# Edge features of a gated graph layer split one layer earlier and kept in device memory; third part of a three-way split taken whole by VectorE

### What is the reference?

```python
# message layer, edge features of 256
e   = relu(edge_attr_256 @ We1 + be1) @ We2 + be2
msg = relu(x[src] + e)
h   = (1 + eps) * x + segment_sum(msg, dst)
x   = layernorm(x + relu(h @ Wn1 + bn1) @ Wn2 + bn2)
# gated layer, edge features of 64
ei   = concat(x[src], edge_attr_64)
core = relu(ei @ W1 + b1) @ W2 + b2
gate = sigmoid(ei @ Wg + bg)
y    = layernorm(segment_sum(gate * core, dst) + x) * gamma + beta
out  = layernorm(x + y)
```

### What does the change do?

- In the message layer SyncE also loads the 64 edge features of each block, its first 256 edges on partitions 0 to 63 and its last 256 on partitions 64 to 127. ScalarE makes the high part, GpSimd the low part, and SyncE stores both in a table `eparts` in device memory.
- In the gated layer one load for each block brings high and low part, one under the other, straight into `xh`. ScalarE's copy and GpSimd's subtraction of that layer are gone. The matmul of the low part becomes high part (64 rows) times low weights, and the first one runs both halves against the high weights.
- VectorE makes `low` of the gated layer for the whole block in one instruction, one step later and after the product `m1` of the first pair of the next block; GpSimd's quarter is gone. `rf` and the gate's sum are also one instruction for each block; two PSUM banks become one tensor of 1024 for that.

```diff
@@ syncE
+            def load_attr(b, half, q):
+                if at_least(b, 2):
+                    sp.wait_ge(e_lo, b - 1)
+                w = tiles_of(b) * P // 2
+                for h in range(2):
+                    sp.dma_start(er[h * DE:(h + 1) * DE, q, 0:w], eaT[:, bass.ds(b * BLK + h * w, w)]).then_inc(e_loaded[q], 16)
+            def store_attr(b, half, q):
+                sp.wait_ge(e_lo, b + 1)
+                w = tiles_of(b) * P // 2
+                for h in range(2):
+                    sp.dma_start(eparts[:, :, bass.ds(b * BLK + h * w, w)].rearrange("n f e -> f n e"),
+                                 ex[h * DE:(h + 1) * DE, q, :, 0:w].bitcast(F32)).then_inc(e_stored[q], 16)
+            def step0(b, half, q):
+                if inside(b):
+                    load0(b, half, q)
+                if inside(b - 2):
+                    load_attr(b - 2, half - 1, q)
+                if inside(b - 4):
+                    store_attr(b - 4, half - 2, q)
             def load1(b, half, q):
                 if at_least(b, 2):
-                    sp.wait_ge(L[1]["lo_done"], b - 1)
+                    sp.wait_ge(L[1]["u_mm"], 2 * (b - 1))
+                    sp.wait_ge(L[1]["h_mm"], KD * (b - 1))
...
-                sp.dma_start(raw[0:DE, q, 0, 0:tiles_of(b) * P], eaT[:, bass.ds(b * BLK, tiles_of(b) * P)]).then_inc(loaded[1][q], 16)
-                sp.dma_start(raw[DE:P, q, 0, 0:tiles_of(b) * P], eaT[:, bass.ds(b * BLK, tiles_of(b) * P)]).then_inc(loaded[1][q], 16)
+                e = tiles_of(b) * P
+                sp.dma_start(xh[:, q, 0, 0:e].bitcast(F32), eparts.rearrange("n f e -> (n f) e")[:, bass.ds(b * BLK, e)]).then_inc(loaded[1][q], 16)
@@ gpsimd
+            def attr_lo(b, q):
+                pool.wait_ge(e_hi, b + 1)
+                w = tiles_of(b) * P // 2
+                nc.gpsimd.tensor_tensor(ex[:, q, 1, 0:w], er[:, q, 0:w], ex[:, q, 0, 0:w].bitcast(F32),
+                                        ALU.subtract).then_inc(e_lo, 1)
             def step0(b, half, q):
                 gather(0, b, half, q, xtab, D)
+                attr_lo(b, q)
...
             def step1(b, half, q):
-                if not isinstance(b, int) or b + 1 < NBLK:
-                    gather(1, b + 1, half + (q == 1), 1 - q, ptab, 2 * D)
-                if inside(b - 2):
-                    part2_last(b - 2, q)
-                if not isinstance(b, int) or b + 1 < NBLK:
-                    lo(1, b + 1, 1 - q, 1)
+                gather(1, b + 1, half + (q == 1), 1 - q, ptab, 2 * D)
@@ scalar
+            def attr_hi(b, half, q):
+                act.wait_ge(e_loaded[q], 32 * (half + 1))
+                if at_least(b, 2):
+                    act.wait_ge(e_stored[q], 32 * half)
+                w = tiles_of(b) * P // 2
+                nc.scalar.activation(ex[:, q, 0, 0:w], er[:, q, 0:w], ACT.Copy).then_inc(e_hi, 1)
@@ tensor (th_mm; u_mm likewise)
-                    for n, v in enumerate((xh, xl)):
-                        mm = nc.tensor.matmul(bank[k][:, 0:e], wp[:, k * P:(k + 1) * P], v[:, q, 0, 0:e],
-                                              start=False, stop=(n == 1), skip_group_check=True)
+                    nc.tensor.matmul(bank[k][:, 0:e], wp_hi[:, k * P:(k + 1) * P], xh[:, q, 0, 0:e],
+                                     start=False, stop=False, skip_group_check=True)
+                    mm = nc.tensor.matmul(bank[k][:, 0:e], wp[0:DE, k * P:(k + 1) * P], xh[0:DE, q, 0, 0:e],
+                                          start=False, stop=True, skip_group_check=True)
@@ vector, the gated layer
+            def gate_sum(b, half, q):
+                dve.wait_ge(L[1]["u_mm"], 2 * b + pairs_of(b))
+                dve.wait_ge(gathered[1][q], all_gathered(b, half))
+                nt = tiles_of(b)
+                nc.vector.tensor_tensor(gate[:, q, 0:nt, :], u_banks[:, 0:nt * D].rearrange("p (t d) -> p t d", t=nt),
+                                        xg[:, q, 0:nt, D:2 * D], ALU.add).then_inc(L[1]["gate_in"], 1)
+            def rest1(b, q):
+                dve.wait_ge(L[1]["m_done"], 2 * b + pairs_of(b))
+                m = mf[:, q, 0:tiles_of(b), :]
+                nc.vector.tensor_tensor(rf[:, q, 0:tiles_of(b), :], m, upper(m), ALU.subtract).then_inc(L[1]["rest_done"], 1)
+            def low1(b, q):
+                dve.wait_ge(L[1]["rest_done"], b + 1)
+                r = rf[:, q, 0:tiles_of(b), :]
+                nc.vector.tensor_tensor(low[:, q, 0:tiles_of(b), :], r, upper(r), ALU.subtract).then_inc(L[1]["mp2_done"], 1)
                 def step(b, half, q):
                     if inside(b):
                         rl(b, q, 0)
-                    if inside(b - 2) and pairs_of(b - 2) == 2:
-                        part2(1, b - 2, q, 1)
-                    if inside(b):
                         rl(b, q, 1)
-                        gate_sum(b, half, q, 0)
-                        if pairs_of(b) == 2:
-                            gate_sum(b, half, q, 1)
+                        gate_sum(b, half, q)
                     if inside(b - 1):
                         m1(b - 1, 1 - q, 0)
-                        if pairs_of(b - 1) == 2:
-                            m1(b - 1, 1 - q, 1)
-                        if not gen:
-                            one_hot(1, b - 1, 1 - q, gen)
-                        rest(1, b - 1, 1 - q, 0)
+                    if inside(b - 2):
+                        low1(b - 2, q)
+                    if inside(b - 1) and not gen:
+                        one_hot(1, b - 1, 1 - q, gen)
                     if inside(b - 3) and not gen:
                         add_window(1, b - 3, 1 - q, gen)
                     if inside(b - 1):
                         if pairs_of(b - 1) == 2:
-                            rest(1, b - 1, 1 - q, 1)
-                        part2(1, b - 1, 1 - q, 0)
+                            m1(b - 1, 1 - q, 1)
+                        rest1(b - 1, 1 - q)
```

More of the change, by code:

```diff
@@ L110, in gnn_two_layers @@
         ptab = nc.dram_tensor("ptab", [NODES, 2 * D], F32, kind="Internal").ap()
+        eparts = nc.dram_tensor("eparts", [2, DE, TILES * P], F32, kind="Internal").ap()
         we1_raw = sb("we1_raw", [P, KD, HID])
@@ L173, in gnn_two_layers @@
         xl = sb("xl", [P, 2, KD, BLK], F32R)
+        er = sb("er", [P, 2, BLK // 2])
+        ex = sb("ex", [P, 2, 2, BLK // 2], F32R)
         hh = sb("hh", [P, 2, KH, BLK], F32R)
@@ L190, in gnn_two_layers @@
         onehot = sb("onehot", [P, 2, TPB, WIN], BF16)
-        bank = [ctx.enter_context(nc.psum_tensor(f"bank{i}", [P, 512], F32)) for i in range(8)]
+        low_banks = [ctx.enter_context(nc.psum_tensor(f"bank{i}", [P, 512], F32)) for i in range(2)]
+        u_banks = ctx.enter_context(nc.psum_tensor("u_banks", [P, 1024], F32))
+        high_banks = [ctx.enter_context(nc.psum_tensor(f"bank{i}", [P, 512], F32)) for i in range(4, 8)]
+        bank = low_banks + [u_banks[:, 0:512], u_banks[:, 512:1024]] + high_banks
         s_we1, s_we2, s_w2, s_wp = two("s_we1_"), sem("s_we2"), sem("s_w2"), sem("s_wp")
@@ L204, in gnn_two_layers @@
                "slot_done", "oh_done", "acc_done", "u_mm", "rh_done", "rl_done",
-               "gate_in", "gate_done", "mp2_pool", "summed", "all_summed")} for k in range(2)]
+               "gate_in", "gate_done", "summed", "all_summed")} for k in range(2)]
+        e_loaded, e_stored, e_hi, e_lo = two("e_loaded"), two("e_stored"), sem("e_hi"), sem("e_lo")
         loaded = [two("loaded_l0_"), two("loaded_l1_")]
@@ L236, in load0 @@
                 sp.dma_start(raw[:, q, :, 0:tiles_of(b) * P], efT[:, :, bass.ds(b * BLK, tiles_of(b) * P)]).then_inc(loaded[0][q], 16)
+            def load_attr(b, half, q):
[17 more added lines that the diff above has]
+                    store_attr(b - 4, half - 2, q)
             def load1(b, half, q):
                 if at_least(b, 2):
-                    sp.wait_ge(L[1]["lo_done"], b - 1)
-                else:
-                    sp.wait_ge(L[0]["lo_done"], NBLK)
-                sp.dma_start(raw[0:DE, q, 0, 0:tiles_of(b) * P], eaT[:, bass.ds(b * BLK, tiles_of(b) * P)]).then_inc(loaded[1][q], 16)
-                sp.dma_start(raw[DE:P, q, 0, 0:tiles_of(b) * P], eaT[:, bass.ds(b * BLK, tiles_of(b) * P)]).then_inc(loaded[1][q], 16)
+                    sp.wait_ge(L[1]["u_mm"], 2 * (b - 1))
+                    sp.wait_ge(L[1]["h_mm"], KD * (b - 1))
+                else:
+                    sp.wait_ge(L[0]["h_mm"], NBLK * KH)
+                e = tiles_of(b) * P
+                sp.dma_start(xh[:, q, 0, 0:e].bitcast(F32), eparts.rearrange("n f e -> (n f) e")[:, bass.ds(b * BLK, e)]).then_inc(loaded[1][q], 16)
             load0(0, 0, 0)
@@ L258, in _ @@
             load0(3, 1, 1)
+            load_attr(0, 0, 0)
+            load_attr(1, 0, 1)
             sp.dma_start(w2_raw[:, :, :], rows(W2, D)).then_inc(s_w2, 16)
@@ L275, in _ @@
             sp.dma_start(beta_b[:, :], beta.partition_broadcast(P)).then_inc(s_nodew, 16)
```

(117 more changed lines are left out.)

### Where does the old version spend its time?

One profiled execution on the slowest core, in us unless ns is written; L12 is line 12 of the kernel. 1 busy time (PEld: TensorE's weight loads), 2 busy tenths in 40 slices (PEclk: granted clock), 3 DMA queues, 4 the chain that ended last, 5 costly groups with the idle time before them and its releaser, 6 DMA issues.

```text
span 883.2 us, 20495 instructions
## 1 busy us (share of the span) xinstructions
PE 835.4 (95%) x7118; PEld 765.4 (87%) x7118; DVE 636.3 (72%) x1082; ACT 422.0 (48%) x651; POOL 575.9 (65%) x625
## 2 busy tenths in 40 slices
PE   7899999999999999999999989699999999999991
PEld 5799999999999999999999977699999899899980
DVE  5597666776666766666776644398888888888884
ACT  4475566665566665565655431133333333333321
POOL 3687666766666766667666201788888888888830
PEclk9999999999999999999999999899999999999996
DMA  4843233322233222233221102566666666566610
GB/s 156 271 137 95 71 95 95 95 83 78 76 95 95 89 83 68 93 95 95 85 74 57 47 4 71 160 182 181 191 181 184 173 179 184 166 185 184 180 42 31
DMA packets 45705, 103.92 MB, mean 118 GB/s; under 512 B 7981, under 2 KB 13593, under 8 KB 45674
## 3 DMA queue, kind: packets, MB, share of 16 engines
q0 software_dynamic: 20864, 63.89, 25.0%
q1 hardware_dynamic: 24378, 39.62, 14.4%
q10 hardware_dynamic: 432, 0.00, 0.0%
HBM read 100.93 MB, written 2.56 MB: 117 GB/s over the span
## 4 chain that ended last, share of the span: by engine, by line
PE 61%; POOL 17%; issue 9%; DMA 8%; DVE 2%; POOLq 1%; SPq 0%; ACT 0%; ACTq 0%; DVEq 0%
PE bank L570 26%; PE bank L554 25%; POOL xg L311 12%; DMA xg<-ptab,src_slot 6%; PE bank L538 4%; POOL xl L327 3%; DMA be2b<-in_be 1%; PE bank L589 1%; POOL low L360 1%; PE bank L626 1%; PE bank L655 1%; PE bank L723 1%; DMA ptab<-mf_gate 1%; POOL src_slot L299 1%; POOL turn L309 0%
## 5 line engine op out<-in xcount | busy, mean ns | idle before, releaser
L327 POOL TENSOR_TENSOR xl<-raw,xh 128x1024 fp32r<-128x1024 f32 (+2 forms) x81 | 146.7, 1811 | 125.5 <-ACT xh L399 125.5
L311 POOL DMA_INDIRECT xg<-xtab,src_slot x162 | 181.8, 1123 | 43.3 <-issue 43.2
L311 POOL DMA_INDIRECT xg<-ptab,src_slot x162 | 161.4, 996 | 44.2 <-issue 42.8
L570 PE MATMUL bank<-we_l,hh 128*128 128x256 f32 x648 | 183.4, 283 | 0.0
L570 PE MATMUL bank<-we_h,hh 128*128 128x256 f32 x648 | 183.2, 283 | 0.0
L570 PE MATMUL bank<-we_h,hl 128*128 128x256 f32 x648 | 183.2, 283 | 0.0
L860 DVE TENSOR_TENSOR hl<-hf,hh 128x512 fp32r<-128x512 f32 (+1 forms) x164 | 114.7, 702 | 72.4 <-ACT hf L424 72.1
L885 DVE TENSOR_TENSOR low<-rf 128x512 bf16<-128x512 f32 (+1 forms) x162 | 150.1, 927 | 0.1
L494 ACT ACTIVATE hh<-bank 128x512 fp32r<-128x512 f32 (+1 forms) x82 | 48.7, 594 | 200.1 <-PE bank L694 200.1
L554 PE MATMUL bank<-xh,we_h 128*128 128x512 f32 (+1 forms) x328 | 131.9, 402 | 8.3 <-issue 6.9
L421 ACT ACTIVATE hh<-bank,be1c 128x512 fp32r<-128x512 f32 (+1 forms) x164 | 112.3, 685 | 44.4 <-PE bank L554 34.8
(11 more groups left out here) (122 smaller groups left out, 1832.1 us busy)
## 6 DMA issues: line engine op xcount, KB each, us to landing
raw<-in_efT SPq DMA_DIRECT2D x40, 512.0 KB, 3.8
raw<-in_eaT SPq DMA_DIRECT2D x80, 128.0 KB
xg<-xtab,src_slot POOLq DMA_INDIRECT x162, 3.0
xg<-ptab,src_slot POOLq DMA_INDIRECT x162
ptab<-mf_gate SPq DMA_DIRECT2D x5, 250.0 KB
wn<-in_Wn SPq DMA_DIRECT2D x2, 512.0 KB
xn<-in_x SPq DMA_DIRECT2D x1, 625.0 KB
xtab<-yn SPq DMA_DIRECT2D x1, 625.0 KB
```

Source lines behind the costliest of these rows:

```text
L311: nc.gpsimd.indirect_dma_start(xg[:, q, t, 0:width], None, table, bass.IndirectOffsetOnAxis(ap=src_slot[:, q, t:t + 1].bitcast(U32), axis= ...
L327: nc.gpsimd.tensor_tensor(xl[:, q, 0:n, 0:e], raw[:, q, 0:n, 0:e], xh[:, q, 0:n, 0:e].bitcast(F32), ALU.subtract).then_inc(L[k]["lo_done"], 1)
L570: mm = nc.tensor.matmul(bank[4 + c][:, (t % 2) * D:(t % 2 + 1) * D], v[:, q, k, t * P:(t + 1) * P], we2[w][:, k, :], start=(n == 0), stop= ...
```

### How fast was the old version?

| | |
|---|---|
| median of 3 runs | 886.33 us |
| profiled execution, its time | 885.02 us |
| profiled execution, span | 883.2 us |
| TensorE busy | 835.4 us (95%) |
| VectorE busy | 636.3 us (72%) |
| GpSimd busy | 575.9 us (65%) |
| ScalarE busy | 422.0 us (48%) |
| granted clock, mean | 0.985 |

### What did the forecast say?

The prediction took GpSimd to bound the gated layer, TensorE close behind. From 886.3 us it added 2 for the gated layer, +1 for the message layer and -1 for the node stage: 888 us, range 876 to 899.

### Faster or slower?

New time over old: 1.137, so slower.

| | before | after |
|---|---|---|
| median | 887.03 us (4 runs) | 1008.52 us (4 runs) |
| ratio | | 1.137 (1.134 to 1.141) |
| profiled execution, span | 883.2 us | 1006.6 us |
| first to last transposes of the gated layer | 559.3 to 849.0 us | 560.5 to 969.0 us |
| for each block of it (40 steps) | 7.24 us | 10.21 us |

The kernel became 14% slower, far outside the forecast. Of the 123.4 us by which the span grew, 118.8 lie between the first and the last transposes of the gated layer (408.5 - 289.7); it starts 1.2 us later, and what follows it takes 3.4 us more (37.6 against 34.2).

A forecast was written before the change was run, and what follows sets the result against it.

The forecast's parts named there:

- TensorE takes about 6.9 us of a block of 7.27, as before: Gated layer: TensorE, close behind GpSimd as the limit, is occupied about 6.9 us of each 7.27 us block.
- its two terms, 6.16 and 0.87 us: Gated layer, TensorE: 6.16 us from a block's transposes to its scatter, and at most 0.87 us for the scatter.
- The whole third part (`low`) on VectorE ends about 6.6 us after the transposes: Gated layer: 4.71 + 0.68 + 1.22 us, less some overlap; the scatter was free to start at 6.16 us.
- The terms of the forecast: Gated layer block: 6.6 + 0.7 to 0.87 us, less overlap, 7.3 to 7.4, taken as 7.32; +2 us over 41 blocks.
- GpSimd bounds the gated layer now, and would need 5.4 us a block after the change: Gated layer: GpSimd is full before; the change takes 1.28 and some 0.6 us a block off it, leaving about 5.4.
- If the third part ends before the scatter's turn, a block falls to 7.0 us: Gated layer, the faster case: 7.0 us a block and 876 us in all; faster by over 1% had chance 0.25.
- Message layer +1 us, node stage -1 us: Outside the gated layer: added copy, subtraction and transfers cost +1 us in the message layer; two fewer small splits save 1.

### Why was the prediction wrong?

**The main cause.** Forecast were 888 us, measured 1008.5. The change lets the second matmul of each product of the edge features run over 64 rows instead of 128, between matmuls of 128. TensorE does not keep its pace over a change of the row count. Matmuls of 256 columns start 0.31 us apart there and 0.12 among their like. Six such matmuls make twelve changes a block, and they cost about 2.2 us at full clock (9.65 us between the transposes of two blocks, against 7.46 on average with 128 rows throughout). The granted clock fell in part of the blocks on top. This is shown from both sides. With the low weights padded to 128 rows by zeros, and nothing else altered, the changed kernel took 897.6 us and not 1008.5. With 64 rows in that matmul and nothing else, the kernel before took 1005.9 us (one run) and not 885.2. And with the matmuls of 64 rows in one run, so with 2 changes a block, the changed kernel took 908.6 us (one run).

The Trainium skill has a rule that bears on this, in "TensorEngine Tiling (Array Packing)", Key Properties: "Mode switching requires drain: Changing tiling mode (not just tile) drains the TensorE". The trace agrees if going from `128*128` to `64*128` is such a change of mode: the starts are 0.31 us apart at a change and 0.12 between two of 64 rows. The drain itself is not seen in a trace. The skill's "TensorE: Matmul & The Clock Gate", Step-by-step: what each phase is for, says that weight loads are pulled ahead of running matmuls where the row groups do not conflict or the load goes to the background weight buffer, and that the number of rows does not matter to a load's time. The loads of 64 and of 128 rows do take 0.18 and 0.19 us here, but at a change they no longer start one matmul ahead, as the weight loads of the changed kernel show (L738 and L739 are the matmuls of 128 and of 64 rows, L752 the product behind them, all of 128):

```profile
705.88 0.19 PEld L738 LDWEIGHTS u_banks<-wp_hi,xh 128*128 128x128 f32 x1
706.20 0.18 PEld L739 LDWEIGHTS u_banks<-wp,xh 64*128 64x128 f32 x1
...
707.87 0.19 PEld L752 LDWEIGHTS bank<-w_h,hh 128*128 128x128 f32 x1
707.99 0.19 PEld L752 LDWEIGHTS bank<-w_l,hh 128*128 128x128 f32 x1
```

The load of L739 starts at 706.20, with its own matmul; the load of L752 at 707.99 starts with the matmul before its own (L752 `w_l,hh` starts at 708.11). Whether the late load is the cause of the longer step or goes along with a drain, no run separates.

Point by point:

- **TensorE takes about 6.9 us of a block of 7.27, as before.** This is the step that failed. The prediction read TensorE's time from the kernel before and carried it over to the changed one. The rows of six matmuls a block changed, which the diff shows in `wp[0:DE, ...]`, and it gave that no price. Measured: 9.65 us in a block at full clock, 10.21 on average. The 6.9 was a little low too: its two terms, 6.16 and 0.87 us, make 7.03, and in blocks without a wait it needed just that (6.98 and 7.08 us, with 128 rows and the third part as before).
- **The clock.** It was not in the prediction. It is 1.00 from 620 to 840 us in the kernel before and 0.93 in the changed one. In blocks of the changed kernel, transposes to transposes (columns: length; busy time of PE, PEld, DVE, ACT, POOL; granted clock; DMA share; GB/s):

```profile
691.65:702.79 11.14, 10.79 (x76) 8.58 (x73) 6.75 (x10) 2.14 (x3) 5.47 (x7) 0.85 0.52 145
702.79:712.44 9.65, 9.41 (x79) 7.15 (x75) 6.82 (x10) 2.14 (x3) 3.45 (x5) 1.00 0.38 106
```

  A block with a stretch at the lower level (1.2 GHz instead of 2.4) takes 11.14 us instead of 9.65. By an estimate from these figures the clock costs 40 x (10.21 - 9.65) = 22 us over the layer, and the changes themselves 40 x (9.65 - 7.46) = 88 us: together 110 of the 111 us. In the trace 21 of the 40 blocks take 9.5 to 9.7 us.
- **The whole third part (`low`) on VectorE ends about 6.6 us after the transposes, behind the moment at which the scatter could start.** Right, and in its size too. With 128 rows throughout the transposes start at 702.57, the product at 707.35, 4.78 us after them, and the third part ends at 707.96 + 1.26 = 709.22:

```profile
707.96 1.26 DVE L1031 TENSOR_TENSOR low<-rf 128x1024 bf16<-128x1024 f32 x1
```

  That is 6.65 us after the transposes, and TensorE waits 10.3 us for it in 220. What this costs was put too low. The terms of the forecast gave 7.3 to 7.5 us a block, of which it took 7.32; measured is 7.46 with 128 rows. Putting the third part, `rf` and VectorE's order back as they were, with 128 rows, took 886.6 us instead of 897.6: the third part costs 11 us where 2 were forecast. In the two traces 40 x (7.46 - 7.33) = 5 us of it lie between the first and the last transposes and 3 behind them (37.5 against 34.2 us), where the prediction had put nothing. The gated layer also began 1.4 us later in the one trace; the cause of that is open.
- **GpSimd bounds the gated layer now, and would need 5.4 us a block after the change.** It was full before: 186.8 us busy and 32.6 between the gathers, of 220. After the change it had room, but less than forecast. With 128 rows throughout it needed 6.6 us a block (153.8 busy and 40.5 between the gathers, in 29.5 blocks), above all since issuing a gather took 1.20 us on average and no longer 1.00. Why it did is open.
- **If the third part ends before the scatter's turn, a block falls to 7.0 us.** It did not. With the subtraction gone and the third part as before, the scatter waits no more, and the block is 7.33 us, no faster than before (7.24). TensorE by itself needs 7.0 us there. In 13 of some 30 blocks it waits for a gather, 0.30 us a block on average. The gathers hang in a chain over two blocks: transposes, gate's sum, four gathers, landing, transposes of the block after next. One such round took 14.89 us where TensorE alone would have needed 14.06. So GpSimd had time left (it waited 19.1 us for the gate's sum from 620 to 840 us) and its gathers still came late. The chain is read from the trace. One run bears on it: with the third part ahead of the gate's sum, which puts that sum 1.2 us later, the block went to 7.83 us, against 7.46 with the third part behind it, and TensorE's wait for the gathers from 0.5 to 24.4 us in 220. No run takes the gathers out of that chain.
- **Message layer +1 us, node stage -1 us.** The sum held; the two terms were not measured apart. All of the edge features' part with 128 rows is +1 us, which cannot be told from none (ratio 0.9985 to 1.0035). The first transposes of the gated layer start at 559.0 to 561.1 us in the traces of the five kernels with the new message layer, and at 558.9 and 559.3 in the two without. So the added copies and transfers are almost wholly hidden behind TensorE there.

So two terms were too low. The change of the row count was priced at nothing and took 111 us. The rest of the change was put at 888 us and took 897.6, for the most part by the third part.

### What carries over to other kernels?

Before dropping a matmul to 64 rows to save half of its contraction, look at its neighbours: between matmuls of 128 rows each change costs 0.1 to 0.2 us on TensorE, as much as the matmul of 256 columns itself (0.12 us), and zeros under the weights cost nothing. When a diff keeps the number and the columns of the matmuls, compare their rows too before carrying TensorE's time over. And relieving the engine that is full gains only as far as the next limit: here TensorE needed 7.0 of the 7.27 us itself, and the gathers, whose buffer the gate's sum frees, came too late for it in part of the blocks, so that a block stayed at 7.3 us.

### What did the runs show of the hardware?

- A change of the row count, 128 to 64 or back: the next matmul of 256 columns starts 0.31 us after the last instead of 0.12; two matmuls of 64 rows in a row are 0.12 us apart.
- The granted clock falls with such alternation (0.93 and 0.88 from 620 to 840 us in the two kernels that have it) although the trace calls TensorE busy almost throughout. Stretches of 5 us of the changed kernel, with the same columns:

```profile
685.00:690.00 5.00, 5.00 (x32) 4.13 (x32) 2.96 (x4) 1.13 (x2) 0.88 (x2) 1.00 0.25 73
690.00:695.00 5.00, 4.76 (x44) 3.22 (x43) 3.95 (x7) 1.35 (x3) 3.39 (x5) 1.00 0.58 156
695.00:700.00 5.00, 5.00 (x21) 4.28 (x21) 1.79 (x2) 0.79 (x1) 1.17 (x2) 0.66 0.38 107
```

  It is 1.00 up to 695 us. The eight products of 128 and 64 rows in turn run from 694.14, and in the stretch that follows it is 0.66 on average, so at the lower of its two levels for most of it. With 128 rows throughout the clock was 0.99 to 1.00 from 620 to 840 us, and with as many matmuls of 64 rows in one run it was 1.00. The Trainium skill, "TensorE: Matmul & The Clock Gate", Part 1: The HAM clock gate, says that a monitor sets the clock by how busy the engine has been. The trace does not show this: the spans of the matmuls, whose ends are modelled, fill 95% of these stretches and more, where the clock falls as where it does not. What in the alternation makes it fall is open.
